# Second attention of a two-layer gated block: second pair's scores behind the first's, last pair's context transposed sooner

**Profiler page.** How to read it: one execution, slowest core, us unless ns; L and a number is a source line. 1 busy time by engine, 2 the same in 40 slices (tenths; PEclk the granted TensorE clock), 3 DMA queues, 4 the chain that set the end, 5 groups by cost and what they waited for, 6 DMA issues and landing times.

```text
span 348.4 us, 8382 instructions
## 1 busy us (share of the span) xinstructions
PE 320.2 (92%) x3382; PEld 256.7 (74%) x3382; DVE 234.0 (67%) x441; ACT 216.7 (62%) x339; POOL 125.4 (36%) x133
## 2 busy tenths in 40 slices
PE   7797999999999999999999888999988788998984
PEld 7466878888887887788777777778776645767883
DVE  6688767757858677578586463479999733334964
ACT  3544777568666775775666376977766536444564
POOL 6898547249353262362300181044561200001100
PEclk9999999999999999999999999999999999999998
DMA  8299937939759479288493854900000000000001
GB/s 226 59 223 245 239 87 165 244 88 235 186 138 223 111 182 236 80 205 196 121 208 84 273 153 129 225 2 2 1 0 0 2 0 2 0 3 3 0 2 26
DMA packets 15242, 40.10 MB, mean 115 GB/s; under 512 B 3978, under 2 KB 8202, under 8 KB 15204
## 3 DMA queue, kind: packets, MB, share of 16 engines
q1 hardware_dynamic: 13588, 35.16, 41.1%
q0 software_dynamic: 1328, 4.00, 4.7%
q10 hardware_dynamic: 288, 0.41, 0.4%
HBM read 18.13 MB, written 0.23 MB: 53 GB/s over the span
## 4 chain that ended last, share of the span: by engine, by line
PE 65%; DVE 21%; ACT 7%; issue 5%; POOL 2%; DVEq 0%; ACTq 0%; POOLq 0%
PE bank L417 11%; PE bank L494 10%; PE banks L470 9%; DVE rowmax L1233 8%; PE bank L404 5%; PE bank L393 4%; PE banks L762 3%; PE bank L866 2%; DVE h_lo L1318 2%; ACT probs L972 2%; PE bank L717 2%; PE bank L398 1%; PE bank L425 1%; PE banks L393 1%; PE bank L718 1%
## 5 line engine op out<-in xcount | busy, mean ns | idle before, releaser
L1233 DVE TENSOR_REDUCE rowmax<-bank 128x1 f32<-128x500 f32 x168 | 108.8, 676 | 26.0 <-PE bank L494 24.2
L972 ACT ACTIVATE probs<-banks 125x896 f32<-125x896 f32 x96 | 85.1, 917 | 35.0 <-PE bank L417 21.4
L494 PE MATMUL bank<-k_hi,qd_hi 128*128 128x500 f32 x168 | 69.7, 451 | 5.4 <-DVE rowmax L1233 2.1
L470 PE MATMUL banks<-q_st,k_st 97*125 97x224 f32 x384 | 59.3, 283 | 2.1 <-ACT probs L972 1.0
L470 PEld LDWEIGHTS banks<-q_st,k_st 97*125 97x125 f32 x384 | 52.5, 188 | 9.9 <-ACT probs L972 4.3
L494 PEld LDWEIGHTS bank<-k_hi,qd_hi 128*128 128x128 f32 x168 | 29.6, 189 | 18.6 <-DVE rowmax L1233 11.5
L417 PE MATMUL bank<-probs,v_aug 125*18 125x112 f32 x1536 | 41.5, 260 | 1.0 <-ACT probs L972 1.0
L417 PEld LDWEIGHTS bank<-probs,v_aug 125*18 125x18 f32 x1536 | 35.4, 98 | 8.7 <-ACT probs L972 5.8
L1547 POOL CAST k_hi<-k_f 128x500 fp32r<-128x500 f32 x21 | 12.6, 600 | 71.8 <-ACT k_f L904 66.8
L1610 POOL TENSOR_TENSOR w_lo<-w_sb,w_hi 128x512 fp32r<-128x512 f32 x16 | 22.7, 1425 | 28.9 <-DVE w_hi L1264 28.5
L1534 POOL TENSOR_TENSOR k_lo<-k_f,k_hi 128x500 fp32r<-128x500 f32 x24 | 30.0, 1252 | 4.2 <-ACT k_f L904 1.1
(11 more groups left out here) (248 smaller groups left out, 565.8 us busy)
## 6 DMA issues: line engine op xcount, KB each, us to landing
k_st<-k_hi SPq DMA_DIRECT2D x64, 187.5 KB, 4.8
ctx_nat<-ctx_in SPq DMA_DIRECT2D x9, 672.0 KB
k_st<-k_lo SPq DMA_DIRECT2D x28, 187.5 KB, 6.0
ctx<-ctx_in SPq DMA_DIRECT2D x6, 672.0 KB
w_sb<-w_in POOLq DMA_DIRECT2D x4, 512.0 KB, 8.1
q_st<-qd_hi SPq DMA_DIRECT2D x64, 28.0 KB, 1.9
late<-late_in POOLq DMA_DIRECT2D x1, 861.5 KB, 8.6
q_st<-qd_lo SPq DMA_DIRECT2D x28, 28.0 KB, 2.2
```

Of the source, the lines that this page charges most:

```text
L470: last = mm(bank[2 * (t % 2) + g // 2][0:KT, GC * (g % 2):GC * (g % 2) + GC], k_st[par][0:97, g, KT * t:KT * t + KT], q_st[0:97, par, GC * ...
L494: mm(bank[row_bank(b, u)][:, 0:CH], qd_hi[:, o, 128 * c:128 * c + 128], k_hi[:, o, CH * m:CH * m + CH], start=True, stop=True).then_inc(se ...
L972: A(probs[0:KT, (NT * b + t) % RING, :].rearrange("p (a c) -> p a c", a=2), ps_all[0:KT, 2 * (t % 2):2 * (t % 2) + 2, 0:2 * GC], ACT.Exp). ...
L1233: V.tensor_reduce(rowmax[:, NCH * c + m:NCH * c + m + 1], bank[row_bank(b, u)][:, 0:CH], AX.X, ALU.max)\
```

**Old kernel.**

- Median of 3 runs: 351.05 us (349.7 to 353.61)
- Profiled execution: its own time: 350.3 us
- Profiled execution: span: 348.4 us
- Mean granted TensorE clock: 0.996
- TensorE matmul (PE) busy: 320.2 us, 92%
- VectorE (DVE) busy: 234.0 us, 67%
- ScalarE (ACT) busy: 216.7 us, 62%
- GpSimd (POOL) busy: 125.4 us, 36%

**Task.**

```python
x = x + tanh(g_xattn[0]) * L0_xattn(layernorm(x), ctx, ctx)   # 16 heads
x = x + tanh(g_ffn[0])   * L0_moe(layernorm(x))               # 8 experts
x = x + tanh(g_xattn[1]) * L1_xattn(ctx, ctx, layernorm(x))   # 1 head
x = x + tanh(g_ffn[1])   * L1_ffn(layernorm(x))               # quantised weights, convolution

def L1_xattn(k, v, q):
    kp, vp, qp = k @ Wk.T, v @ Wv.T + bv, q @ Wq.T + bq
    probs = softmax(qp @ kp.T / sqrt(128))
    return (probs @ vp) @ Wo.T + bo
```

**Patch.** The second pair's scores get banks 4 to 6 (`ps_high`) and a row buffer of their own, and are issued directly behind the first pair's. The last pair's transposed context gets memory of its own (in the first layer's weight buffer `w1_sb`), and its six pieces are transposed ahead of the first scores; eight of ten filler matmuls (`keep_warm`) go. The second exponential stands on ScalarE between the second and the third eviction of the first pair's transposes. The weight sums move ahead of the scores, into bank 3. Two memsets on GpSimd move behind the last scores.

```diff
-        p_row = at("p_row", KST1, [128, SK])[:, :]
+        p_row = [at(f"p_row{i}", (KST1, QS)[i], [128, SK])[:, :] for i in range(2)]
...
-        ctxT_pair = [t[:, :, :] for t in (ctx_T, ctxT_1, ctxT_2, ctx_T)]
+        ctxT_3 = w1_sb[:, 0:2 * SK].rearrange("p (b k) -> p b k", b=2)
+        ctxT_pair = [ctx_T[:, :, :], ctxT_1[:, :, :], ctxT_2[:, :, :], ctxT_3]
...
         def turn_bank(item):
+            if item[0] == "P" and item[1] == 0:
+                return (3, 7)[item[2] % 2]
             return 3 + TURNS.index(item) % 2
+        def pair_banks(p):
+            return ps_high[:, 0:NCH, :] if p == 1 else ps_all[:, 0:NCH, :]
+        def out_bank(p):
+            return bank[2 if p == 0 else 5]
...
         def piece1_bank(n):
-            return n % 4 if n < 18 else 6 + n % 2
+            return n % 4
...
# TensorE
-            ctx_transposes(12, 18)
-            keep_warm(8, bank[4])
+            ctx_transposes(12, 22)
+            keep_warm(2, bank[4])
             transpose_x("ln2")
-            keep_warm(2, bank[4])
+            ctx_transposes(22, 23)
             pe.wait_ge(sem("ln2_xT"), 1)
             pe.wait_ge(sem("folded"), 1)
             mm(bank[6][:, 0:NTOK], wqk1[:, :], x_T[:, :], start=True, stop=True).then_inc(sem("qt_mm"), 1)
+            ctx_transposes(23, 24)
             def pair_scores(p):
-                if p >= 1:
-                    pe.wait_ge(sem("exp1_done"), p)
-                else:
+                if p == 0:
                     pe.wait_ge(sem("qt_pad"), 1)
-                    pe.wait_ge(sem("ctx1_T"), 18)
-                if p == 3:
                     pe.wait_ge(sem("ctx1_T"), 24)
+                if p >= 2:
+                    pe.wait_ge(sem("exp1_done"), p - (p == 2))
                 for j in range(NCH):
+                    if (p, j) == (2, 2):
+                        pe.wait_ge(sem("c_nat"), 1)
...
-            pair_scores(0)
-            ctx_transposes(18, 24)
-            weight_sums()
+            pe.wait_ge(sem("ctx1_T"), 24)
+            weight_sums()
+            pair_scores(0)
+            pair_scores(1)
+            pe.wait_ge(sem("w_scale"), 1)
             for p in range(NB // 2):
-                if p + 1 < NB // 2:
+                if 1 < p + 1 < NB // 2:
                     pair_scores(p + 1)
                 pe.wait_ge(sem("exp1_done"), p + 1)
...
# ScalarE
-            evac_ctx(12, 18)
+            evac_ctx(12, 22)
             act.wait_ge(sem("ln2_xnT"), 1)
             A(x_T[:, :], bank[MBANK][:, 0:NTOK], ACT.Copy).then_inc(sem("ln2_xT"), 1)
+            evac_ctx(22, 23)
...
               scale=float(D) ** -0.5, bias=c0[:, 1:2]).then_inc(sem("qt_pad"), 1)
+            evac_ctx(23, 24)
...
-            act.wait_ge(sem("s1_mm"), 1)
-            evac_ctx(18, 21)
             pair_exp(0)
-            evac_ctx(21, 24)
             for p in range(NB // 2):
                 for j in range(NCH):
...
                     A(p_T[0:KT, 512 * j:512 * j + 512], bank[turn_bank(("P", p, j))][0:KT, :], ACT.Copy).then_inc(sem("p_T"), 1)
+                    if (p, j) == (0, 1):
+                        pair_exp(1)
                 if p >= 1:
                     evac_c(p - 1)
-                if p + 1 < NB // 2:
+                if 1 < p + 1 < NB // 2:
                     pair_exp(p + 1)
...
# VectorE
-            pair_max(0)
-            weight_means()
+            weight_means()
+            pair_max(0)
+            pair_max(1)
             for p in range(NB // 2 - 1):
-                pair_max(p + 1)
+                if p >= 1:
+                    pair_max(p + 1)
```

More of the change, by code:

```diff
@@ L162, in flamingo_kernel @@
         ctx_pair = [t[:, :, :] for t in (ctx_nat, ctx_1, ctx_2, ctx_3)]
-        ctxT_pair = [t[:, :, :] for t in (ctx_T, ctxT_1, ctxT_2, ctx_T)]
+        ctxT_3 = w1_sb[:, 0:2 * SK].rearrange("p (b k) -> p b k", b=2)
+        ctxT_pair = [ctx_T[:, :, :], ctxT_1[:, :, :], ctxT_2[:, :, :], ctxT_3]
         hconv = w1_sb[:, 0:FC * NB * SP1].rearrange("p (c b s) -> p c b s", c=FC, b=NB)
-        ps = [ctx.enter_context(nc.psum_tensor(f"bank{i}", [128, 512], fp32)) for i in range(4, 8)]
+        ps_high = ctx.enter_context(nc.psum_tensor("bank", [128, 4, 512], fp32))
         ps_all = ctx.enter_context(nc.psum_tensor("banks", [128, 4, 512], fp32))
-        bank = [ps_all[:, i, :] for i in range(4)] + [p[:, :] for p in ps]
+        bank = [ps_all[:, i, :] for i in range(4)] + [ps_high[:, i, :] for i in range(4)]
         SBANK, OBANK, MBANK = 4, 6, 7
@@ L654, in ctx_transposes @@
                             pe.wait_ge(sem(f"pair_loaded{p}"), 64)
+                    if n == 18:
+                        pe.wait_ge(sem("w1_parts"), E)
                     if n == 12:
@@ L658, in ctx_transposes @@
                     if n >= 4:
-                        pe.wait_ge(sem("ctx1_T"), n - 1 if n >= 20 else n - 3)
+                        pe.wait_ge(sem("ctx1_T"), n - 3)
                     for i in range(TPC):
@@ L750, in _ @@
             mm(bank[6][:, 0:NTOK], wqk1[:, :], x_T[:, :], start=True, stop=True).then_inc(sem("qt_mm"), 1)
+            ctx_transposes(23, 24)
             def pair_scores(p):
-                if p >= 1:
-                    pe.wait_ge(sem("exp1_done"), p)
-                else:
+                if p == 0:
                     pe.wait_ge(sem("qt_pad"), 1)
-                    pe.wait_ge(sem("ctx1_T"), 18)
-                if p == 3:
                     pe.wait_ge(sem("ctx1_T"), 24)
+                if p >= 2:
+                    pe.wait_ge(sem("exp1_done"), p - (p == 2))
                 for j in range(NCH):
+                    if (p, j) == (2, 2):
+                        pe.wait_ge(sem("c_nat"), 1)
                     for bb in range(2):
-                        last = mm(bank[j][64 * bb:64 * bb + 64, 0:CH], qt_pad[:, 2 * p + bb, :],
+                        last = mm(pair_banks(p)[64 * bb:64 * bb + 64, j, 0:CH], qt_pad[:, 2 * p + bb, :],
                                   ctxT_pair[p][:, bb, CH * j:CH * j + CH], start=True, stop=True)
@@ L783, in output_projection @@
             def output_projection(hf):
-                if hf == 0:
-                    pe.wait_ge(sem("ctx1_T"), 24)
                 pe.wait_ge(sem("c_T"), HB // 2 * (hf + 1))
@@ L842, in weight_sums @@
                 pe.wait_ge(sem("w_abs"), 2)
-                mm(bank[5][:, 0:2], ones[:, :], wsc[:, 0:2], start=True, stop=True).then_inc(sem("w_sum"), 1)
+                mm(bank[3][:, 0:2], ones[:, :], wsc[:, 0:2], start=True, stop=True).then_inc(sem("w_sum"), 1)
+            pe.wait_ge(sem("ctx1_T"), 24)
+            weight_sums()
             pair_scores(0)
-            ctx_transposes(18, 24)
-            weight_sums()
+            pair_scores(1)
+            pe.wait_ge(sem("w_scale"), 1)
             for p in range(NB // 2):
-                if p + 1 < NB // 2:
+                if 1 < p + 1 < NB // 2:
                     pair_scores(p + 1)
@@ L855, in _ @@
                         t = TPC * j + i
-                        last = tp(m[0:KT, 128 * i:128 * i + 128], p_row[:, KT * t:KT * t + KT], ident)
+                        last = tp(m[0:KT, 128 * i:128 * i + 128], p_row[p % 2][:, KT * t:KT * t + KT], ident)
                     last.then_inc(sem("pt_done"), 1)
@@ L859, in _ @@
                     transpose_c(p - 1)
-                if p == 0:
-                    pe.wait_ge(sem("w_scale"), 1)
                 for t in range(NT):
@@ L865, in _ @@
                     for bb in range(2):
-                        last = mm(bank[5][64 * bb:64 * bb + 64, 0:D], p_T[0:KT, 128 * t + 64 * bb:128 * t + 64 * bb + 64],
+                        last = mm(out_bank(p)[64 * bb:64 * bb + 64, 0:D], p_T[0:KT, 128 * t + 64 * bb:128 * t + 64 * bb + 64],
                                   ctx_pair[p][0:KT, bb, D * t:D * t + D], start=(t == 0), stop=(t == NT - 1))
@@ L1049, in _ @@
               scale=float(D) ** -0.5, bias=c0[:, 1:2]).then_inc(sem("qt_pad"), 1)
+            evac_ctx(23, 24)
             def pair_exp(p):
                 act.wait_ge(sem("max1_done"), p + 1)
-                if p >= 1:
-                    act.wait_ge(sem("pt_done"), NCH * p)
-                A(p_row.rearrange("p (a c) -> p a c", a=NCH), ps_all[:, 0:NCH, 0:CH], ACT.Exp, bias=den1[:, p % 2, 0:1],
+                if p >= 2:
+                    act.wait_ge(sem("pt_done"), NCH * (p - 1))
+                A(p_row[p % 2].rearrange("p (a c) -> p a c", a=NCH), pair_banks(p)[:, :, 0:CH], ACT.Exp, bias=den1[:, p % 2, 0:1],
                   accum_out=den1[:, p % 2, 1:2]).then_inc(sem("exp1_done"), 1)
@@ L1356, in weight_means @@
                 dve.wait_ge(sem("w_sum"), 1)
-                link(V.tensor_scalar(wsc[:, 4:6], bank[5][:, 0:2], 1.0 / (D * F), 1e-5, ALU.mult, ALU.max))
+                link(V.tensor_scalar(wsc[:, 4:6], bank[3][:, 0:2], 1.0 / (D * F), 1e-5, ALU.mult, ALU.max))
                 V.reciprocal(wsc[:, 6:8], wsc[:, 4:6]).then_inc(sem("w_scale"), 1)
@@ L1449, in pair_max @@
```

(16 more changed lines are left out.)

**Effect.** The kernel now needs 1.1% less time.

| | before | after |
|---|---|---|
| Median of the runs made with the first result | 350.78 us (349.7 to 353.61) | 346.81 us (346.34 to 347.94) |
| Ratio, 95% interval | | 0.9885 (0.9852 to 0.9919) |
| Profiled execution: span | 348.4 us | 344.4 us |
| Mean granted TensorE clock | 0.996 | 0.997 |
| TensorE matmul busy | 320.2 us, 92% | 317.4 us, 92% |

The account below looks back on a forecast made before the run. TensorE was taken as the limit of the second attention, except at its start. Exponentials' transposes 3.9 us sooner, with some 0.2 us lost to the held eviction, left 3.7 us: 347.3 us, range 345.6 to 349.2.

Parts of the forecast that it names:

- The main cause: Second attention's start: the second pair's scores, some 2.6 us, run while the first pair's maximum and exponential run.
- both halves in one sum: Early context transposes and second scores directly behind the first, counted together: exponentials' transposes start at 288.7 instead of 292.62, 3.9 us.
- Four pieces hidden ahead of the token copy: ScalarE's four more context evictions end near 279.1, just before the copy of the normalised tokens at 279.50 needs it.
- The charge for the last piece and the weight sums: Before the first scores: weight sums wait for the last eviction's bank, 0.7 us; scores start near 282.5 instead of 281.84.
- the saving up to the exponentials' transposes: Second attention: the first transpose of the exponentials can start at 288.7 instead of 292.62, 3.9 us sooner.
- The second exponential ahead of the third eviction: On ScalarE, this order holds the last third of the first pair's products by some 0.2 us.
- The rest just shifts: From the third pair's scores, 297.41 before, order is unchanged and TensorE-bound, so everything behind moves by 3.7 us.
- The slower side: Without eight fillers the clock halves through both score blocks: over 6 us double, about 354 us; slower by over 1%: 0.08.

**Why the prediction was right, and where its terms were off.**

The forecast was 347.3 us; 346.81 us were measured, and 347.49 and 346.9 us when the changed kernel ran twice more. The main cause is the one named. TensorE has to wait for the first pair's row maximum and exponential (1.72 and 1.51 us) in any case. Before, it had the last pair's context transposes for that time, and did the second pair's scores (2.67 us) behind the exponential. Now the context is transposed sooner and those scores fill the wait, so the transposes of the exponentials start 3.62 us sooner. With the scores put back behind the exponential, and TensorE kept busy with fillers in the wait, the kernel took 349.88 us where the changed one beside it took 346.9; with the context transposes put back behind the scores it took 349.34 us where the changed one took 347.49.

*The change needs both halves.* Counted from the token transposes behind the experts, the last step of TensorE ahead of the change, the third pair's scores start at 24.41 us before and at 20.92 us after: 3.49 us. With the second scores put back behind the exponential, early context transposes and busy wait kept, they start at 23.68 us; with the context transposes put back behind the scores, at 23.67 us. So by these traces either half alone, as it was placed there, is worth 0.7 us, and 2.0 us come only together. The wait holds one of the two pieces of work; whichever is left out stands behind the exponential, for 2.7 us (scores) or 3.65 us (transposes, which go at the pace of their evictions). Nor did the transposes fit the old wait: the exponential started 0.72 us after the maximum had ended, behind an eviction (286.34 and 287.06 us), and 1.3 us of transposes, evictions and weight sums stood behind it. The forecast counted both halves in one sum and said nothing of this, but its sum was that of both.

*Four pieces hidden ahead of the token copy.* The forecast had ScalarE done 0.4 us before the copy needs it, at the old pace of 0.5 us a piece. The four additional evictions ended 0.49 us before the copy was released: they cost nothing.

*The charge for the last piece and the weight sums* was put at 0.7 us. It measured 0.87 us (first scores at 9.71 us instead of 8.84 behind the token transposes): 0.48 us for the eviction and 0.38 us for the sums. With the sums moved to another bank, free of that eviction, the scores started at 8.85 us and all behind them 0.79 us sooner, which the change as made leaves unused. The charge is 0.17 of the 0.28 us by which the saving up to the exponentials' transposes, 3.62 us, fell short of 3.9; the rest is spread over the chain behind it, 6.29 us from the first scores to those transposes where 6.2 were forecast.

*The second exponential ahead of the third eviction* was put at 0.2 us; from the exponentials' first transposes to the third scores it went from 4.79 to 4.92 us, 0.13 us. Of this 0.09 us lies in the first pair's products, 2.86 us on the chain where the kernel before had 2.77:

```profile
294.64 2.77 PE bank L866 x48
```

So the second exponential cost at most 0.09 us.

*The rest just shifts.* From the third scores to the end it was 51.0 us in both kernels. So the forecast of 3.7 us stands against 3.5 us that belong to the change. The medians of the three measurements gave 4.0, 3.1 and 3.6 us. In the first one's traces the span went from 348.4 to 344.4 us, 4.0 us: the other half microsecond was there before TensorE reaches the change (token transposes at 272.48 against 273.00 us), and that step scatters from 272.48 to 273.21 us over eight traces. 3.5 us is one per cent of 350.8 us, so on which side of one per cent a median falls is luck: the ratios were 0.9885, 0.9908 and 0.9889.

*The slower side* was a clock at half speed through the scores for want of the eight fillers. Its price was too high by its own numbers: the two blocks of scores take 2.7 us each, so both at half speed cost at most 5.4 us more and not over 6. And it did not come: the granted clock of the trace is 1.00 from 276 us through these scores. The context transposes stand where the fillers did, and the wait is filled by scores, with 1.1 us of idle time left in it; that this is what kept the clock up is a reading, and no run tests it alone. The worry was sound one step further on: with the second scores made to wait and nothing put in their place, TensorE idled 3.53 us, the clock fell to 0.50, the scores took 5.27 us instead of 2.7, and the kernel took 352.3 us, all the gain lost. With fillers in that wait the clock stayed at 1.00. So the context transposes in the old wait may have kept the clock up as well; no run shows it by itself.

**What to carry to other kernels.**

Where an engine must wait for a chain on two others, list all the work that could be done in that wait, and all that could go into other idle time, and place them together: here, by the traces, either move alone was worth 0.7 us and both 3.5 us. Put into the wait what needs no other engine, and elsewhere what has to be evicted as it goes. When work is taken out of a wait of TensorE's, look at the granted clock of what comes behind it before pricing the move. To tell half a microsecond in 350, count from the last step that both kernels share: there three traces of one kernel agreed to 0.01 us, while the medians of one and the same kernel differed by 0.7 us.

**What the runs showed of the hardware.**

An idle TensorE cost nearly as much as the work that had been moved: 2.5 us for the lost clock, 2.65 us for the scores' place, both up to the transposes of the exponentials. With the second pair's scores held back until the exponential, TensorE idled 3.53 us, and the granted clock read 0.72 between 287 and 288 us and 0.50 (1.2 GHz) from 288 us. It was back between 294 and 295 us, after more than five microseconds of matrix work, all at half speed. Gaps of 1.11 us (the changed kernel) and 0.66 us (with fillers in the wait) left it at 1.00. The Trainium skill, page "TensorE: Matmul & The Clock Gate", section "Loop structure matters more than you think", has a loop whose products run cold since a long DMA wait stands ahead of each. The trace agrees, though the wait here is for ScalarE: 5.27 us for scores that take 2.7 us at full clock.

The fall may not come in every execution: with that idle wait the runs took 349.27 to 354.11 us, and the fastest had a mean granted clock of 0.997 where the profiled one (352.26 us) had 0.983. Only the profiled one has a trace. That the gap is what scatters these times is not shown: the kernel before, without it, also had a run of 353.76 us at 0.983.
